# Decay factors of a scan kept in PSUM, one of its three products moved to GpSimd, and three waits around the last attention put elsewhere

## The edit

- Scan: the decay factors go to two PSUM banks (5 and 6) instead of SBUF, and the rows of C keep two banks instead of four. Of the products with the rows of C, every third (unit 2, 5, 8, ...) is made by GpSimd from a copy of that row in SBUF, which ScalarE makes. ScalarE makes denom_inv two units earlier against the decay factors; the buffers of the GpSimd product and of the scan's output get four places instead of two; TensorE adds a product up two units later.
- Causal attention, start: TensorE and VectorE wait for c_setup after the projections instead of before them.
- Causal attention, end: `attended` of the last batch runs on VectorE instead of GpSimd. TensorE ranks batch 0 before the logits of batch 2 and the last output projection; ScalarE makes the weight of batch 0 ahead of the rows of batch 1. In the layers whose routing begins early, VectorE places batch 2 before it scales batch 3.

```diff
--- before.py
+++ after.py
@@ -247,7 +247,10 @@
...
-        C_BANKS, Y_BANKS = (2, 3, 5, 6), (4, 7)
+        C_BANKS, A_BANKS, Y_BANKS = (2, 3), (5, 6), (4, 7)
...
-        m_a = WK[:, mb + 2048:mb + 4096].rearrange("p (c s) -> p c s", c=4)
-        m_u = WK[:, mb + 4096:mb + 5120].rearrange("p (c s) -> p c s", c=2)
+        m_u = WK[:, mb + 2048:mb + 4096].rearrange("p (c s) -> p c s", c=4)
+        m_c = WK[:, mb + 4096:mb + 5120].rearrange("p (c s) -> p c s", c=2)
         m_bx = WK[:, mb + 5120:mb + 6144].rearrange("p (c s) -> p c s", c=2)
-        m_h = WK[:, mb + 6144:mb + 7168].rearrange("p (c s) -> p c s", c=2)
+        m_h = m_z
...
+        def by_pool(m):
+            return m % 3 == 2
+
+        def pool_before(m):
+            return m // 3
+
+        def wait_g(eng, m):
+
+            if by_pool(m):
+                eng.wait_ge(m_gp_ready, pool_before(m) + 1)
+            else:
+                eng.wait_ge(m_g_ready, m + 1 - pool_before(m))
...
@@ -289,23 +307,28 @@
                   .then_inc(m_rows_ready, 1)
...
-            for i in range(NB * NS + 3):
-                if i < NB * NS:
+            for i in range(NU + 5):
+                if i < NU:
                     b, n = divmod(i, NS)
                     if i >= 2:
                         pe.wait_ge(m_bx_ready, i - 1)
                     nc.tensor.matmul(P[:, i % 2, :], pick_row[:, n:n + 1].broadcast_to([128, 128]), m_bc[:, b, :],
-                                     start=True, stop=True)
-                    if i >= 4:
-                        pe.wait_ge(m_g_ready, i - 3)
-                    nc.tensor.matmul(P[:, C_BANKS[i % 4], :], pick_row[:, NS + n:NS + n + 1].broadcast_to([128, 128]),
-                                     m_bc[:, b, :], start=True, stop=True).then_inc(m_bc_ready, 1)
-                if i >= 3:
-                    b, n = divmod(i - 3, NS)
-                    pe.wait_ge(m_g_ready, i - 2)
+                                     start=True, stop=True).then_inc(m_b_ready, 1)
+                if 0 <= i - 1 < NU:
+                    b, n = divmod(i - 1, NS)
+                    if i >= 3:
+                        if by_pool(i - 3):
+                            pe.wait_ge(m_c_copied, pool_before(i - 3) + 1)
+                        else:
+                            wait_g(pe, i - 3)
+                    nc.tensor.matmul(P[:, C_BANKS[(i - 1) % 2], :], pick_row[:, NS + n:NS + n + 1].broadcast_to([128, 128]),
+                                     m_bc[:, b, :], start=True, stop=True).then_inc(m_c_ready, 1)
+                if i >= 5:
+                    b, n = divmod(i - 5, NS)
+                    wait_g(pe, i - 5)
                     if n == 0 and b >= 2:
                         pe.wait_ge(x_done, b)
-                    nc.tensor.matmul(P[:, Y_BANKS[b % 2], :], ident[:, :], m_g[:, (i - 3) % 4, :],
+                    nc.tensor.matmul(P[:, Y_BANKS[b % 2], :], ident[:, :], m_g[:, (i - 5) % 4, :],
                                      start=n == 0, stop=n == NS - 1).then_inc(m_y_ready, 1)
...
-            for i in range(0, NB * NS, 2):
+            def decay(i):
                 b, n = divmod(i, NS)
                 for q in range(2):
+                    if i >= 2:
+                        act.wait_ge(m_r_ready, i + q - 1)
                     nc.scalar.activation(m_l[:, q, :], delta[:, b, :], ACT.Ln, scale=m_half[:, n + q:n + q + 1],
                                          bias=const(K_ONE)).then_inc(m_sp_ready, 1)
                 for q in range(2):
...
                       .then_inc(m_r_ready, 1)
+
+            decay(0)
+            for i in range(0, NU, 2):
+                if i + 2 < NU:
+                    decay(i + 2)
                 for q in range(2):
+                    if i >= 2:
+                        act.wait_ge(m_h_ready, i + q - 1)
+                    act.wait_ge(m_r_ready, i + q + 1)
+                    nc.scalar.activation(P[:, A_BANKS[q], :], m_r[:, (i + q) % 4, :], ACT.Copy, scale=2.0, bias=-1.0)\
+                      .then_inc(m_a_ready, 1)
+                for m in (i - 1, i):
+                    if m >= 0 and by_pool(m):
+                        k = pool_before(m)
+                        act.wait_ge(m_c_ready, m + 1)
+                        if k >= 2:
+                            act.wait_ge(m_gp_ready, k - 1)
+                        nc.scalar.activation(m_c[:, k % 2, :], P[:, C_BANKS[m % 2], :], ACT.Copy).then_inc(m_c_copied, 1)
+
+        def scan_pool(pool):
+            for i in range(NU + 3):
+                if i < NU:
+                    pool.wait_ge(m_r_ready, i + 1)
+                    if i == 0:
+                        pool.wait_ge(m_u_ready, 1)
                     if i >= 4:
-                        act.wait_ge(m_h_ready, i + q - 3)
-                    act.wait_ge(m_r_ready, i + q + 1)
-                    nc.scalar.activation(m_a[:, (i + q) % 4, :], m_r[:, (i + q) % 4, :], ACT.Copy, scale=2.0, bias=-1.0)\
-                      .then_inc(m_a_ready, 1)
-
-        def scan_pool(pool):
-            for i in range(NB * NS):
-                pool.wait_ge(m_r_ready, i + 1)
-                if i == 0:
-                    pool.wait_ge(m_u_ready, 1)
-                if i >= 2:
-                    pool.wait_ge(m_bx_ready, i - 1)
-                nc.gpsimd.tensor_tensor(m_u[:, i % 2, :], wsq[:, i // NS, :], m_r[:, i % 4, :], ALU.mult)\
-                  .then_inc(m_wr_ready, 1)
+                        pool.wait_ge(m_bx_ready, i - 3)
+                    nc.gpsimd.tensor_tensor(m_u[:, i % 4, :], wsq[:, i // NS, :], m_r[:, i % 4, :], ALU.mult)\
+                      .then_inc(m_wr_ready, 1)
+                m = i - 3
+                if m >= 0 and by_pool(m):
+                    pool.wait_ge(m_h_ready, m + 1)
+                    pool.wait_ge(m_c_copied, pool_before(m) + 1)
+                    if m >= 4:
+                        pool.wait_ge(m_y_ready, m - 3)
+                    nc.gpsimd.tensor_tensor(m_g[:, m % 4, :], m_h[:, m % 4, :], m_c[:, pool_before(m) % 2, :], ALU.mult)\
+                      .then_inc(m_gp_ready, 1)
...
-            for i in range(NB * NS + 2):
-                if i < NB * NS:
-                    dve.wait_ge(m_bc_ready, i + 1)
+            for i in range(NU + 2):
+                if i < NU:
+                    dve.wait_ge(m_b_ready, i + 1)
                     dve.wait_ge(m_wr_ready, i + 1)
                     if i >= 2:
                         dve.wait_ge(m_h_ready, i - 1)
-                    nc.vector.tensor_tensor(m_bx[:, i % 2, :], m_u[:, i % 2, :], P[:, i % 2, :], ALU.mult)\
+                    nc.vector.tensor_tensor(m_bx[:, i % 2, :], m_u[:, i % 4, :], P[:, i % 2, :], ALU.mult)\
                       .then_inc(m_bx_ready, 1)
-                if 1 <= i <= NB * NS:
+                if 1 <= i <= NU:
                     m = i - 1
                     dve.wait_ge(m_bx_ready, m + 1)
                     dve.wait_ge(m_a_ready, m + 1)
-                    if m >= 2:
-                        dve.wait_ge(m_g_ready, m - 1)
-                    nc.vector.tensor_tensor_scan(out=m_h[:, m % 2, :], data0=m_a[:, m % 4, :], data1=m_bx[:, m % 2, :],
+                    if m >= 4:
+                        wait_g(dve, m - 4)
+                    nc.vector.tensor_tensor_scan(out=m_h[:, m % 4, :], data0=P[:, A_BANKS[m % 2], :], data1=m_bx[:, m % 2, :],
                                                  initial=0.0, op0=ALU.mult, op1=ALU.add).then_inc(m_h_ready, 1)
-                if i >= 2:
+                if i >= 2 and not by_pool(i - 2):
                     m = i - 2
                     dve.wait_ge(m_h_ready, m + 1)
+                    dve.wait_ge(m_c_ready, m + 1)
                     if m >= 4:
                         dve.wait_ge(m_y_ready, m - 3)
-                    nc.vector.tensor_tensor(m_g[:, m % 4, :], m_h[:, m % 2, :], P[:, C_BANKS[m % 4], :], ALU.mult)\
+                    nc.vector.tensor_tensor(m_g[:, m % 4, :], m_h[:, m % 4, :], P[:, C_BANKS[m % 2], :], ALU.mult)\
                       .then_inc(m_g_ready, 1)
-                b, late = divmod(i - 4, NS)
-                if b >= 1 and late == 0 or i == NB * NS + 1:
+                b, late = divmod(i - 7, NS)
+                if b >= 1 and late == 0 or i == NU + 1:
                     b = b if late else b - 1
                     dve.wait_ge(m_y_ready, NS * (b + 1))
                     own.link(nc.vector.scalar_tensor_tensor(out=m_o, in0=y[:, b, :], scalar=col("D_skip"),
@@ -1018,8 +1065,8 @@
             q, sw = layers.index(p), p in swiglu
             constants, scaled, route, place, table = moe_front_dve(dve, own, p)
             if p in early:
+                place(2)
                 scaled(3)
-                place(2)
                 route(3)
                 place(3)
             else:
@@ -1819,7 +1866,6 @@
         def causal_pe(pe, p):
             start(pe, p, by_chunk=True)
             norm_pe(pe, norm_of[p][0], x, p)
-            pe.wait_ge(c_setup, 2)
```

(26 more changed lines are left out.)

## The program it belongs to

```python
# layer 1: the scan, N = 16 states for each of D = 128 channels
delta = soft_clamp(softplus(xn @ W_delta + b_delta)); Bp = xn @ W_B; C = xn @ W_C
half_dA = 0.5 * delta[..., None] * -exp(A_log)
denom_inv = 1.0 / jnp.maximum(1.0 - half_dA, STAB_EPS)
A_bar = (1.0 + half_dA) * denom_inv                 # the decay factors
Bx = sqrt(delta)[..., None] * Bp[:, :, None, :] * denom_inv * xn[..., None]
def step(h, inp):
    a_t, bx_t, c_t = inp
    h = a_t * h + bx_t
    return (h, einsum('bdn,bn->bd', h, c_t))        # the product with the rows of C
y = scan(step, ...) + D_skip * xn

x = x + scan_layer(layernorm(x)); x = x + moe(layernorm(x)); x = x + attention(layernorm(x))
x = x + moe(layernorm(x)); x = x + cos_sin_attention(layernorm(x)); x = x + relu_moe(layernorm(x))
x = x + causal_attention(layernorm(x))              # 16 heads of 8
x = x + relu_moe(layernorm(x))                      # 8 experts, 2 for each token
```

## Where the time went without the edit

| what | value |
|---|---|
| median of 3 runs | 1637.27 us (1632.58 to 1638.55) |
| profiled execution, its own time | 1638.49 us |
| its span | 1636.7 us |
| busy in the span | PE 77%, DVE 60%, ACT 55%, POOL 51% |
| granted TensorE clock, mean | 0.896 |

### One profiled run, no edit

The page is one execution under the profiler, slowest core; times in us unless marked ns, Lnnn a source line. Parts: engine busy times, 40 slices in busy tenths (PEclk is TensorE's granted clock), DMA queues, the critical chain, the costliest instruction groups (busy, mean ns, idle before and its releaser), DMA issues.

```text
span 1636.7 us, 26072 instructions
## 1 busy us (share of the span) xinstructions
PE 1266.0 (77%) x8496; PEld 653.7 (40%) x8496; DVE 978.3 (60%) x1936; ACT 892.5 (55%) x1622; POOL 828.6 (51%) x731
## 2 busy tenths in 40 slices
PE   4666634977999999999870996782996888883596
PEld 1222223863223223232240884341883333331485
DVE  4999883755654655546253676544552777755353
ACT  7877542545665665656450554631772466661483
POOL 1888544641765765657516561034683033335484
PEclk8899966989999999999885997895998899995799
DMA  9999603239999000000021222001222012211223
GB/s 265 157 108 152 2 31 114 76 94 196 71 195 53 1 1 0 1 1 1 1 108 54 75 62 62 0 20 38 78 64 60 13 40 54 57 44 38 66 81 101
DMA packets 240612, 107.82 MB, mean 66 GB/s; under 512 B 108642, under 2 KB 232162, under 8 KB 239460
## 3 DMA queue, kind: packets, MB, share of 16 engines
q1 hardware_dynamic: 230500, 85.55, 35.4%
q0 software_dynamic: 9984, 20.60, 3.7%
HBM read 35.79 MB, written 68.21 MB: 64 GB/s over the span
## 4 chain that ended last, share of the span: by engine, by line
PE 60%; DVE 15%; POOL 8%; issue 7%; ACT 4%; DMA 3%; SPq 1%; DVEq 0%; POOLq 0%; ACTq 0%
PE P L480 13%; PE P L1319 8%; POOL s_slots L1102 5%; PE P L1303 5%; DVE WK L416 4%; DVE WK L2071 3%; PE P L910 3%; PE P L1278 3%; PE P L931 2%; PE P L1896 2%; PE P L909 2%; PE P L1334 2%; PE P L911 2%; PE P L1327 2%; PE P L1841 2%
## 5 line engine op out<-in xcount | busy, mean ns | idle before, releaser
L1117 POOL DMA_INDIRECT s_outs<-WK x184 | 220.3, 1197 | 143.7 <-ACT WK L1001 105.0
L1455 POOL TENSOR_TENSOR WK<-WK 128x1024 f32<-128x1024 f32 x96 | 226.4, 2358 | 58.1 <-ACT WK L1404 57.6
L1495 DVE TENSOR_REDUCE y<-P 128x2 f16<-128x1024 f32 x128 | 157.6, 1231 | 150.7 <-PE P L1278 150.7
L1102 POOL DMA_INDIRECT s_slots<-WK x128 | 126.1, 985 | 132.4 <-DVE WK L792 96.1
L480 PE MATMUL P<-WK,w_hl 128*128 128x256 f16 (+1 forms) x1380 | 174.1, 280 | 3.9 <-issue 1.3
L1404 ACT ACTIVATE WK<-P 128x512 f32<-128x512 f32 x256 | 138.9, 595 | 50.5 <-PE P L1306 50.5
L365 POOL TENSOR_TENSOR WK<-WK 128x512 f32<-128x512 f32 x64 | 129.4, 2023 | 57.4 <-ACT WK L349 41.3
L480 PEld LDWEIGHTS P<-WK,w_hl 128*128 (+1 forms) x1380 | 133.4, 105 | 30.5 <-issue 13.2
L1319 PE MATMUL P<-WK 128*64 128x512 f32 x512 | 138.1, 618 | 0.2 <-ACT WK L1404 0.2
L909 PE MATMUL P<-w_hl,WK 128*128 (+1 forms) x644 | 123.8, 221 | 10.0 <-DVE WK L1066 9.9
L2071 DVE CUSTOM_DVE_ANT_0 WK<-P,WK 128x128 bf16<-128x128 f32 (+3 forms) x256 | 110.6, 487 | 28.0 <-PE P L1858 27.9
(11 more groups left out here) (268 smaller groups left out, 2674.5 us busy)
## 6 DMA issues: line engine op xcount, KB each, us to landing
s_slots<-blank SPq DMA_DIRECT2D x4, 10270.0 KB, 73.9
WK<-s_slots SPq DMA_DIRECT2D x92, 130.0 KB
WK<-s_outs SPq DMA_DIRECT2D x32, 256.0 KB, 4.8
c_bounce<-raw SPq DMA_DIRECT2D x16, 256.0 KB, 2.0
s_outs<-WK POOLq DMA_INDIRECT x184
s_slots<-WK POOLq DMA_INDIRECT x128, 2.3
raw<-in_f_up SPq DMA_DIRECT2D x1, 2048.0 KB, 7.7
raw<-in_f_down SPq DMA_DIRECT2D x1, 2048.0 KB, 11.9
```

Source lines behind the costliest of these rows:

```text
L1102: nc.gpsimd.indirect_dma_start(s_slots[q], bass.IndirectOffsetOnAxis(ap=s_pos[:, t, i:i + 1], axis=0), rows_u[:, t, i, :], None).then_inc( ...
L1117: nc.gpsimd.indirect_dma_start(s_outs, bass.IndirectOffsetOnAxis(ap=blk_u[:, slot, t, TOK_SLOT:TOK_SLOT + 1], axis=0), s_o[:, ring, t, :], ...
L1455: nc.gpsimd.tensor_tensor(a_sum[:, g % 2, :, :], first, a_pt[:, m % PBUF, :, :], ALU.add)\
L1495: nc.vector.tensor_reduce(out=a_nm[:, g % 2, t, 0:65:64], in_=P[:, 0:2, :], op=ALU.max, axis=AX.X, negate=True).then_inc(a_max_done, 1)
```

## On the chip

Faster: a run takes 1.2% less time than it did.

| | before | after |
|---|---|---|
| median | 1637.4 us (1632.58 to 1638.55, 4 runs) | 1618.28 us (1616.12 to 1620.89, 4 runs) |
| profiled execution, its own time | 1638.49 us | 1616.94 us |
| its span | 1636.7 us | 1615.2 us |
| granted TensorE clock, mean | 0.896 | 0.895 |

The ratio is 0.9883 with a 95% interval of 0.9856 to 0.9911: 19.1 us faster, inside the range of 1605 to 1630 us and 3.3 us short of the 1615 us forecast.

What follows compares the result with a forecast made beforehand. VectorE was taken to bound the scan, with waits at the causal attention's start and end also on the path that sets the end. Gains of 9.5, 5.5 and 7.5 us sum to 22.5: 1637.3 to 1615 us, range 1605 to 1630.

Steps and rivals of the forecast that it cites:

- GpSimd's multiply was held up by the scan: Scan stage: two SBUF operands seem to hold GpSimd's multiply at 2.06 us; factors in PSUM should give about 1.3 us.
- The prediction's way to a slower kernel: Scan: one PSUM operand still holds GpSimd up, multiplies stay 2.06 us, kernel 1652 us; chance of slower 0.06.
- The scan's 9.5 us: Scan: VectorE loses 21 products of 0.58 us, 12 us in all; less some 2 and about 0.5, 9.5 us gained.
- about 0.1 us for each of these: Scan: where no product stands between, Bx waits for the scan's full 1.22 us, so some 2 us go in all.
- a cost of 0.5 us: Scan: the later first decay factor costs about 0.5 us.
- The causal attention's earlier start, 5.5 us: Causal attention start: normalised rows ready at 1255.68, projections start only at 1261.35, so 5.5 us are gained.
- The end of the attention, 7.5 us: Causal attention end: batch 0's ranks wait behind the output projection; GpSimd's scatters start about 8 us earlier, 7.5 us taken.

## Afterwards

### Why the prediction came close, and which of its terms were mis-sized

The kernel became 19.1 us faster (1637.4 to 1618.28 us, ratio 0.9883, 0.9856 to 0.9911), where 22.5 us were forecast. The main cause is two things together, told apart by a kernel with the scan's part alone, which took 1631.33 us: the scan gave 5.9 us, and the moved waits and orders around the attentions the other 13.1 us, by difference (the moves alone were not timed). The direction and the total held; the terms under them did not all.

**GpSimd's multiply was held up by the scan: right, and it was the precondition.** The step said that a scan with both operands in SBUF holds GpSimd's multiply up, and that with one operand in PSUM it takes about 1.3 us. It measured 1.29 us (2.02 on average before). With the factors back in SBUF the multiplies took 1.79 us, the scans themselves rose from 1.22 to 1.64 us, and the kernel took 1651.63 us, slower than before. The Trainium skill's page "SBUF — State Buffer", section "Who interferes with whom", says that a VectorE instruction with two SBUF inputs contends with a GpSimd instruction that reads SBUF; the traces agree, at 1.79 us for a multiply with the factors in SBUF against 1.29 us with them in PSUM. The prediction's way to a slower kernel, that a PSUM operand would not end the hold-up, did not happen.

**The scan's 9.5 us: close in the loop, by other parts than forecast, and too much in the time.** The loop, first product with B to last product with C, went from 156.9 to 147.9 us, 9.0 us. With all products left on VectorE and the factors in PSUM it took 154.65 us, so 6.8 us are the 21 products that went to GpSimd. This is less than 21 x 0.58 = 12.2 us, because a product with B that follows a scan directly starts 1.35 us after the scan's start and not 1.14: it waits for the scan's end, for want of a product between them. The prediction had allowed about 0.1 us for each of these; 0.21 was measured, 4.4 us in all. The other 2.3 us of the loop came with the rest of the scan's change, which the forecast had charged with a cost of 0.5 us; 1.6 of them were won by the tenth unit, where the kernel before had waited 1.16 us for GpSimd once and had one scan of 1.61 us. So the 9.0 us come near the 9.5 partly by luck. Behind the loop 1.2 us were lost (last product to the end of the last row add: 2.95 us before, 4.12 after; TensorE now adds a product up two units later). That leaves 7.9 us in the trace of the changed kernel and 6.6 us in that of the scan's part alone, whose timed runs say 5.9 us (4.1 to 8.2).

**The causal attention's earlier start, 5.5 us: the step that failed in size.** The projections did start 5.6 us earlier, counted from the last row add of the layer ahead (15.5 to 9.9 us). But the gap was priced at its whole length, as if the work behind it went at the same pace. In the changed kernel's trace the projections ran at a granted clock of 0.50 in their first 5 us, behind a gap of 3.1 us, the lower of the clock's two levels, and made six matmuls; before, behind a gap of 8.7 us, these 5 us had a mean granted clock of 0.71 and nine matmuls. The stage from that row add to the last value product was shortened by only 217.6 - 215.3 = 2.3 us. With the waits put back the stage took 219.0 us (the first 5 us at 0.60, seven matmuls) and the kernel 1619.83 us, so the move is worth 3.7 us by the trace and 1.6 us by the medians, which do not resolve it. In two other traces with the early start the projections began at a granted clock of 1.00 behind the same gap, and the stage took 211.4 and 211.5 us. What decides between the two levels was not found.

**The end of the attention, 7.5 us: right in kind, somewhat too much.** The claim was that the ranks of batch 0 stood behind an output projection they do not need, and that the row of 32 scatters on GpSimd sets the end. With that end put back as it was the kernel took 1623.0 us; in its trace the first scatter starts 20.2 instead of 13.95 us behind the last value product and the end comes 5.8 us later. So 6.3 us at the first scatter and 4.7 to 5.8 us at the end. That the row of scatters sets the end is borne out by all eight traces: the 32 scatters follow each other with pauses of 0.3 us (one pause of 1.6 us in one trace), and from the end of the last of them to the end of the program it takes 110.0 to 111.3 us.

**Not priced: the order of place and scale in the third expert layer.** The same edit also acts in this earlier layer, where GpSimd had waited 10.83 us for VectorE to place batch 2, behind a scaling of batch 3 that was not yet due. The pause fell to 3.76 us, a pause of 2.85 us ahead of batch 3 is new, and the layer went from 140.3 to 136.3 us. The three parts of the waits as traces show them, 3.7 + 5.8 + 4.0 = 13.5 us, agree with the 13.1 us that were timed between the scan's part alone and the whole change. The medians of the kernels in which one part was put back do not add up to that: 1.6 + 4.7 - 0.3 = 6.0 us, each with an interval of several us. It stays open how much of the 4.0 us reaches the end: with the old order put back the kernel took 1618.02 us, no more than the 1618.28 of the changed one, and its trace shows why for one execution: the attention that follows ran its first projections at full clock and made up 3.9 us (211.4 against 215.3). Whether the order brings about that difference of the clock or merely met it was not shown; alone it does not set it, since the kernel with the factors back in SBUF has the new order and the full clock.

The sum came out near the truth partly by luck: all three terms were too large (by 3.6 us in the scan, 2 to 4 us at the attention's start, 2 to 3 us at its end), and a gain of up to 4 us was missed.

### What to carry to other kernels

Before work is moved to GpSimd, look at how long its instructions take where VectorE is quiet and where it is busy (1.26 against 2.06 us here): if they differ, put one operand of VectorE's two-operand instruction into PSUM first, or both engines hold each other up. An instruction that is taken out of VectorE's order also took up the latency between its neighbours, so count its start-to-start time less the wait that becomes visible (0.58 less 0.21 us here). An idle gap on TensorE that is cut is worth its length only if the clock behind it is the same; and look for every layer that a shared helper's order acts in.

### What the runs showed of the hardware that was not expected

- The hold-up between a scan with two SBUF operands and GpSimd's multiply goes both ways: a scan of 1.22 us took 2.27 us when a GpSimd multiply had started 0.07 us before it, and GpSimd's mean went to 1.79 us in the same kernel.
- The last row add of a batch in the scan stage, which also has two SBUF operands, took 1.00 us on average in the changed kernel (0.69 to 1.35 us) and 0.69 us before; what held it up was not tested.
- The granted clock of the projections in their first 5 us behind a gap of 3.1 us on TensorE was 0.50 in three traces and 1.00 in two, with 6 and 12 matmuls; the stage differed by 3.9 us. Behind a gap of 8.7 us it was 0.60 to 0.71 in three traces, with 7 to 9 matmuls.
